# Delta-rule attention with a sparse FFN: a head's columns read in place, and the first inverse formed in two halves

## What was changed

`hc` and `hg` are gone, and so are the copies into them: GpSimd, ScalarE and VectorE read the head's columns in `cols` and `g_cols`. `turn_system` forms only the even columns of the transposed systems, all eight in one bank, and `first_inverse` masks those in one product. In a 2 x 2 block of the first inverse the odd column is that of the identity, and a new copy of ScalarE, `inverse_odds`, writes those columns from `ident16`.

```diff
-        hc = sb("hc", [P, 2, KINDS, NT, PV])
-        hg = sb("hg", [P, 2, 2, NT, PV], F16)
+        def head_cols(s):
+            return slice(head(s) * PV, head(s) * PV + PV)
+        def col(kind, s, t, p_):
+            h = head(s) * PV + p_
+            return cols[:, kind, blk(s) * TL + t, h:h + 1]
+        def over_tiles(ap):
+            return ap.unsqueeze(1).unsqueeze(1).broadcast_to([P, TL, PV, P])
+        def by_tiles(ap):
+            return ap.rearrange("p (t v) s -> p t v s", v=PV)
+        def evens(ap):
+            return ap.rearrange("p u (b h) -> p u b h", h=2)[:, :, :, 0]
+        def odds(ap):
+            return ap.rearrange("p u (b h) -> p u b h", h=2)[:, :, :, 1]
...
 GpSimd, decay_operand (masked_beta likewise, from cols[:, BETA])
-                    gp.tensor_tensor(g_le[:, part], le16[:].unsqueeze(1).broadcast_to([P, U, P]),
-                                     hg[:, par(s), part, ts].rearrange("p t v -> p (t v)").unsqueeze(2)
-                                     .broadcast_to([P, U, P]), ALU.mult).then_inc(sig("g_le"), 1)
+                    gp.tensor_tensor(by_tiles(g_le[:, part]), over_tiles(le16[:]),
+                                     g_cols[:, part, ts, head_cols(s)].unsqueeze(3).broadcast_to([P, TL, PV, P]),
+                                     ALU.mult).then_inc(sig("g_le"), 1)
...
 TensorE
+            even_ident = ident16[:].rearrange("p (b h) -> p b h", h=2)[:, :, 0]
             def turn_system(s):
                 need(pe, "a1", N(s) + 1)
                 for u in range(U):
-                    ins = m(bB[u // 4][:, (u % 4) * P:(u % 4) * P + P], a1[:, ring(s), u], ident16[:])
-                    if u % 4 == 3:
-                        ins.then_inc(sig("x0_ps"), 1)
+                    ins = m(bB[0][:, u * HP:u * HP + HP], a1[:, ring(s), u], even_ident)
+                ins.then_inc(sig("x0_ps"), 1)
...
             def level_rows(l, s):
                 if l == 0:
-                    need(pe, "iv", n * 2 + 2)
+                    need(pe, "iv", n + 1)
+                    need(pe, "io", n + 1)
...
 ScalarE
+            def inverse_odds(s):
+                n = N(s)
+                need(act, "h_ps", (n - 1) * 2)
+                A(odds(inv[:, ring(s)]), ident16[:].rearrange("p (b h) -> p b h", h=2)[:, :, 1].unsqueeze(1)
+                  .broadcast_to([P, U, HP]), ACT.Copy).then_inc(sig("io"), 1)
...
                     values_turned(1, s1)
+                    inverse_odds(s1)
...
                 if s2:
                     inverse_right(5, s2)
                 if s0:
                     last_tap(2, s0)
...
 VectorE
-            def head_columns(h, p_):
-                hs = slice(h * PV, h * PV + PV)
-                V.tensor_copy(hg[:, p_], g_cols[:, :, :, hs]).then_inc(sig("hc"), 1)
-                V.tensor_copy(hc[:, p_], cols[:, :, :, hs]).then_inc(sig("hc"), 1)
...
-                    need(dve, "eb", n - q)
-                    need(dve, "qs", (n - q) * 4)
-                    head_columns(head(s) + 1, to)
...
             def first_inverse(s):
-                for h in range(2):
-                    need(dve, "x0_ps", n * 2 + h + 1)
-                    V.tensor_tensor(inv[:, ring(s), 4 * h:4 * h + 4], grid(bB[h]),
-                                    mask[:, 0, :].unsqueeze(1).broadcast_to([P, 4, P]), ALU.mult).then_inc(sig("iv"), 1)
+                need(dve, "x0_ps", n + 1)
+                V.tensor_tensor(evens(inv[:, ring(s)]), bB[0][:].rearrange("p (u b) -> p u b", u=U),
+                                mask[:, 0].rearrange("p (b h) -> p b h", h=2)[:, :, 0].unsqueeze(1).broadcast_to([P, U, HP]),
+                                ALU.mult).then_inc(sig("iv"), 1)
```

More of the change, by code:

```diff
@@ L41 @@
 BETA, EG, NEGP, BSUF, KINDS = 0, 1, 2, 3, 4
+COLS_READY = 3
 QCOLS, ZCOL, OCOL, WCOLS = 512, 1024, 1536, 2048
@@ L376, in decay_operand @@
                 n = N(s)
-                need(pool, "hc", (head(s) + 1) * 2)
                 need(pool, "e_ps", n * 2)
+                if n == 0:
+                    pool.wait_ge(sig("g_cols"), 2)
                 ts = slice(blk(s) * TL, blk(s) * TL + TL)
                 for part in range(2):
-                    gp.tensor_tensor(g_le[:, part], le16[:].unsqueeze(1).broadcast_to([P, U, P]),
-                                     hg[:, par(s), part, ts].rearrange("p t v -> p (t v)").unsqueeze(2)
-                                     .broadcast_to([P, U, P]), ALU.mult).then_inc(sig("g_le"), 1)
+                    gp.tensor_tensor(by_tiles(g_le[:, part]), over_tiles(le16[:]),
+                                     g_cols[:, part, ts, head_cols(s)].unsqueeze(3).broadcast_to([P, TL, PV, P]),
+                                     ALU.mult).then_inc(sig("g_le"), 1)
             def queries_low(s):
@@ L401, in masked_beta @@
                 n = N(s)
-                need(pool, "hc", (head(s) + 1) * 2)
                 need(pool, "eb", n)
+                if n == 0:
+                    pool.wait_ge(sig("cols_ready"), COLS_READY)
                 ts = slice(blk(s) * TL, blk(s) * TL + TL)
-                gp.tensor_tensor(b_le[:], le[:].unsqueeze(1).broadcast_to([P, U, P]),
-                                 hc[:, par(s), BETA, ts].rearrange("p t v -> p (t v)").unsqueeze(2)
-                                 .broadcast_to([P, U, P]), ALU.mult).then_inc(sig("b_le"), 1)
+                gp.tensor_tensor(by_tiles(b_le[:]), over_tiles(le[:]),
+                                 cols[:, BETA, ts, head_cols(s)].unsqueeze(3).broadcast_to([P, TL, PV, P]),
+                                 ALU.mult).then_inc(sig("b_le"), 1)
             def decay_beta(s):
@@ L877, in body @@
                 if s1:
-                    need(pe, "vv", N(s1) * 2 + 2)
+                    need(pe, "vv", N(s1) * 2 + 1)
                     turn_system(s1)
@@ L889, in body @@
                 if s0:
-                    need(pe, "iv", N(s0) * 2)
+                    need(pe, "iv", N(s0))
                     turn_keys(s0)
@@ L894, in body @@
                 if s0:
-                    need(pe, "iv", N(s0) * 2)
+                    need(pe, "vv", N(s0) * 2)
                     turn_queries(s0)
@@ L978, in gate @@
                 if u == 0:
-                    pe.wait_ge(sig("iv"), STEPS * 2)
+                    pe.wait_ge(sig("iv"), STEPS)
                     pe.wait_ge(sig("pt"), STEPS)
@@ L1210, in first_scaled @@
                 need(act, "qs_ps", n)
+                if n == 0:
+                    act.wait_ge(sig("cols_ready"), COLS_READY)
                 for g in range(BG):
                     for p_ in range(PV):
-                        c_, t = (g * PV + p_) * P, blk(s) * TL + 2 * g
+                        c_ = (g * PV + p_) * P
                         A(us[:, c_:c_ + P], bS[0][:, c_:c_ + P], ACT.Copy,
-                          scale=hc[:, par(s), BSUF, t, p_:p_ + 1]).then_inc(sig("us"), 1)
+                          scale=col(BSUF, s, 2 * g, p_)).then_inc(sig("us"), 1)
             def first_kept(s):
@@ L1235, in query_part @@
                     for p_ in range(PV):
-                        c_, t = (g * PV + p_) * P, blk(s) * TL + 2 * g + 1
+                        c_ = (g * PV + p_) * P
                         A(qs[:, c_:c_ + P], bS[0][:, c_:c_ + P], ACT.Copy,
-                          scale=hc[:, par(s), EG, t, p_:p_ + 1]).then_inc(sig("qs"), 1)
+                          scale=col(EG, s, 2 * g + 1, p_)).then_inc(sig("qs"), 1)
             def second_kept(s):
@@ L1553, in _ @@
             decay_columns()
-            head_columns(0, 0)
             dve.wait_ge(sig("mask_done"), 8)
@@ L1665, in second_rest @@
                         V.scalar_tensor_tensor(rr[:, c_:c_ + P], bS[1][:, c_:c_ + P],
-                                               hc[:, par(s), NEGP, blk(s) * TL + t, p_:p_ + 1], v[:, ring(s), t, p_],
+                                               col(NEGP, s, t, p_), v[:, ring(s), t, p_],
                                                ALU.mult, ALU.add).then_inc(sig("rr"), 1)
```

## What the kernel has to compute

```python
def step(S, inp):
    q_t, k_t, v_t, b_t, d_t = inp
    Sk = jnp.einsum('bhi,bhipj->bhpj', k_t, S)
    dv = b_t[..., None] * (v_t - Sk)
    upd = jnp.einsum('bhi,bhpj->bhipj', k_t, dv)
    S = S * d_t[:, :, None, :, None] + upd
    o = jnp.einsum('bhi,bhipj->bhpj', q_t, S)
    return (S, o)
...
beta = jax.nn.sigmoid(jnp.einsum('btc,hc->bth', x, W_b))
dt = jax.nn.softplus(jnp.einsum('btc,hc->bth', x, W_a) + dt_bias)
decay = jnp.exp(-dt * jnp.exp(A_log))
```

## Baseline

| what | value |
|---|---|
| time, median of 3 runs | 2140.26 us (2139.37 to 2140.46) |
| the profiled execution's own time, and its span | 2142.45 us, 2140.7 us |
| TensorE busy (weight loads) | 2038.0 us, 95% (1686.3 us, 79%) |
| VectorE busy | 1954.9 us, 91% |
| ScalarE busy | 1632.9 us, 76% |
| GpSimd busy | 1404.1 us, 66% |
| mean granted TensorE clock | 0.982 of full |
| GpSimd, products for the decay, L381, x128 | 239.9 us, 1897 ns each |
| GpSimd idle before the key norm, L397, x64 | 222.9 us, until VectorE's L1583 |
| ScalarE idle before the last tap, L1118, x256 | 127.9 us, until TensorE |

### Profiler output for the unedited kernel

The page is one execution under the profiler, slowest core; times in us unless marked ns, Lnnn a source line. Parts: engine busy times, 40 slices in busy tenths (PEclk is TensorE's granted clock), DMA queues, the critical chain, the costliest instruction groups (busy, mean ns, idle before and its releaser), DMA issues. The chain is left out here.

```text
span 2140.7 us, 61867 instructions
## 1 busy us (share of the span) xinstructions
PE 2038.0 (95%) x23974; PEld 1686.3 (79%) x23974; DVE 1954.9 (91%) x3216; ACT 1632.9 (76%) x3275; POOL 1404.1 (66%) x896
## 2 busy tenths in 40 slices
PE   5699999999999999999999999999999999998898
PEld 4377888787888888888878888888888888887787
DVE  5689999999999999999999999999999999985998
ACT  3488888888888888888888888888888887885332
POOL 3367667677667777666777666777766677763352
PEclk7799999999999999999999999999999999998999
DMA  2000000000000000000000000000000000003000
GB/s 107 4 2 22 2 22 2 22 2 22 2 22 2 12 12 2 22 2 22 2 22 2 22 2 22 2 2 22 2 22 2 22 2 21 2 9 102 6 24 22
DMA packets 12403, 34.07 MB, mean 16 GB/s; under 512 B 1100, under 2 KB 9420, under 8 KB 9684
## 3 DMA queue, kind: packets, MB, share of 16 engines
q1 hardware_dynamic: 12116, 30.11, 4.0%
HBM read 27.99 MB, written 2.11 MB: 14 GB/s over the span
## 5 line engine op out<-in xcount | busy, mean ns | idle before, releaser
L1567 DVE SCALAR_TENSOR_TENSOR cc<-bank,wc,cc 128x510 f32<-128x510 f32 (+2 forms) x768 | 535.0, 738 | 3.2 <-ACT cc L1118 3.0
L539 PE MATMUL bank<-h,w 128*128 128x512 f16 (+1 forms) x1920 | 421.1, 360 | 4.7 <-DVE cc L1567 2.8
L1193 ACT ACTIVATE inv<-bank 128x512 f16<-128x512 f32 x384 | 231.5, 603 | 89.4 <-PE bank L539 84.4
L415 POOL TENSOR_TENSOR e_b<-ae,b_le 128x1024 f32<-128x1024 f32 x64 | 151.8, 2372 | 214.0 <-ACT ae L1183 214.0
L539 PEld LDWEIGHTS bank<-h,w 128*128 128x128 f16 x1920 | 174.7, 98 | 136.3 <-issue 7.3
L1646 DVE TENSOR_TENSOR yl<-bank,mask 128x512 f16<-128x512 f32 x384 | 263.6, 686 | 19.7 <-PE bank L539 18.0
L1118 ACT ACTIVATE cc<-bank,wc 128x512 f32<-128x512 f32 x256 | 176.1, 688 | 127.9 <-PE bank L539 127.8
L381 POOL TENSOR_TENSOR g_le<-le,hg 128x1024 f16<-128x1024 f16 x128 | 239.9, 1897 | 25.3 <-DVE hc L1522 25.3
L1197 ACT ACTIVATE invT<-bank 128x512 f16<-128x512 f32 x384 | 234.0, 609 | 27.4 <-PE bank L539 27.4
L539 PEld LDWEIGHTS bank<-inv,a 128*128 128x128 f16 x3584 | 186.8, 98 | 59.4 <-ACT inv L1193 18.2
L539 PE MATMUL bank<-inv,a 128*128 128x64 f16 (+1 forms) x3584 | 218.7, 197 | 3.2 <-ACT inv L1193 3.2
(11 more groups left out here) (214 smaller groups left out, 5339.3 us busy)
## 6 DMA issues: line engine op xcount, KB each, us to landing
w_raw<-in_wh SPq DMA_DIRECT2D x16, 1032.0 KB, 4.8
v<-in_x SPq DMA_DIRECT2D x4, 512.0 KB, 4.0
out<-sol SPq DMA_DIRECT2D x16, 128.0 KB, 1.7
w_raw<-in_wgate SPq DMA_DIRECT2D x1, 1024.0 KB, 4.7
cc<-in_wup SPq DMA_DIRECT2D x1, 1024.0 KB, 5.0
pt<-gate_store SPq DMA_DIRECT2D x2, 512.0 KB, 4.2
ae<-in_wdown SPq DMA_DIRECT2D x1, 1024.0 KB, 6.5
sol<-gate_store SPq DMA_DIRECT2D x2, 512.0 KB, 5.7
```

The costliest lines, as they stand in the source:

```text
L415: gp.tensor_tensor(e_b[:, :, 1:P + 1], e_raw, b_le[:], ALU.mult).then_inc(sig("eb"), 1)
L539: return mm(o_, l_, r_, start=start, stop=stop, skip_group_check=True)
L1193: A(lefts(inv[:, ring(s)], l), halves(bL[0], l), ACT.Copy).then_inc(sig("x_ready"), 1)
L1567: V.scalar_tensor_tensor(dst, src, wc[:, par(s), i, 3 - j:4 - j], dst, ALU.mult, ALU.add).then_inc(sig(f"conv{i}"), 1)
```

## Forecast, written ahead of the run

The prediction took TensorE and VectorE nearly together (95% and 91% busy) to bound the loop. It summed 2140 - 29 (copies) - 13 (turning) + 2 (ScalarE delays) = 2100 us, range 2088 to 2121.

## On the chip

The edit saved 1.5% of the run time.

| | before | after |
|---|---|---|
| time, median | 2140.05 us (2139.37 to 2140.46, 4 runs) | 2108.85 us (2104.22 to 2109.74, 4 runs) |
| ratio | | 0.985, interval 0.9833 to 0.9867 |
| span of the profiled execution | 2140.7 us | 2108.0 us |

What follows compares the result with a forecast made beforehand.

Steps and rivals of the forecast that it cites:

- the main term: At head changes, VectorE's column copies make TensorE wait about 1.9 us each; removing them saves 15 x 1.9 = 29 us.
- A second term: On TensorE, turning 8 products of 64 columns instead of 128 saves 0.2 us a step, 64 times, 13 us.
- the copies ahead of the loop: Removing the first head's column copies, made before the loop, saves up to 2 us more.
- the price of the 16-bit copy itself: On VectorE at a head change, one 16-bit column copy takes 2.35 us, so VectorE falls behind and TensorE waits.
- VectorE's 0.6 us a step: In the first inverse, one product of 512 replaces two; the time mostly becomes VectorE idle, at most a few us return.
- ScalarE's copy of the odd columns: A new copy of 512, about 0.6 us a step, fits before a wait with little room; 2 us added for delays.
- GpSimd's reads in place: GpSimd's products read the same number of elements through one more dimension; no cost expected.
- The strongest way that the prediction saw to a slower kernel: Strided reads double GpSimd's three products, 5.7 us a step more; unabsorbed 1.4 us in 64 steps gives about 2190; slower 0.04.

## Afterwards

### Why the prediction was right in sign and size, and where a term was off

The prediction was 2100 us, 40 less than before, in a range of 2088 to 2121; the kernel took 2108.85, 31.2 less. The forecast direction and range held, and so did the main term. A second term was sized at more than twice what came.

**The main cause: the column copies.** The prediction read 1.9 us for each head change from the step times, 15 of them, 29 us. This held. In the trace of before, the step with the copies and the one behind it took 2.0 us more than two plain ones, as VectorE fell behind and TensorE waited for it. With the copies removed and the inverse left as it was, the kernel took 2111.8 us, 31.5 less than the kernel before in the same set of runs (2143.27). Over 60 steps of the loop that one change brought 28.8 us of the whole change's 33.7. The prediction allowed up to 2 us more for the copies ahead of the loop, and left them out of its sum; the 16-bit one took 0.19 us there, and the first output sum starts at 136.34 us before and 136.39 after, so they brought nothing that shows.

**Why a copy of 64 elements cost so much.** The prediction took 2.35 us as the price of the 16-bit copy itself. Nearly all of it is a wait: the copy started 0.08 us after a 2.39 us product of GpSimd began, and ended 0.04 us after it, in all fifteen cases to within 0.01 us. With both copies kept, but issued where GpSimd was idle, the copy took 0.175 us and the kernel 2109.22 us. That the place decides is shown by this run. That GpSimd's product is what holds the copy rests on the ends that agree fifteen times, and fifteen times more in the kernel with the new inverse and the old copies, and on the medians (2.35 us beside the product, 0.175 away from it); no run moved or shortened the product itself. The Trainium skill, page "SBUF — State Buffer", section "Who interferes with whom", says that a VectorE copy in a mode with two ports and a GpSimd instruction share one pair of ports, and that the one that starts second is blocked for the whole of the other's instruction. The traces agree, with 2.35 us against 0.175, and none shows the ports themselves.

**Half of the turned columns: the term that was mis-sized.** The prediction gave 0.2 us for each of 64 steps, 13 us, because turning half the columns is shorter by that and TensorE sets a plain step. TensorE's part did shrink by 0.21 us: from the start of turning to the start of refining it was 0.44 us before and 0.23 after. But a plain step fell only from 28.64 to 28.55 us, about 5 us in 60 steps. With the new inverse alone and the copies kept the kernel took 2136.97 us, 6.3 less. The wrong step was to let TensorE alone set the length of a plain step and to see nothing right behind the turning. The fourth projection needs the bank that VectorE's last tap of the queries (a product of the convolution) reads, and VectorE, which worked without a pause there, ended that tap 0.06 us before the projection began. TensorE arrived 0.12 us early and waited: from refining to that projection it was 0.45 us before and 0.57 after. With one earlier tap product cut from 508 elements to 4, it was 0.45 us again and the step fell to 28.43 us, about the length that the prediction had assumed (28.65 less 0.2).

**VectorE's 0.6 us a step.** One product of the first inverse replaces two. The prediction let the saved time become idle time, and this held: the products ahead of it, not the first inverse, set the time of the last tap, and behind the inverse VectorE stood idle 0.52 us for the products of level 0, where the trace of before shows no idle time. With the new inverse alone VectorE's busy time fell by 40.4 us and the kernel's by 6.3.

**ScalarE's copy of the odd columns.** It took 0.79 us instead of the 0.6 taken for it, and cost nothing that shows: the idle time ahead of the next tap fell from 0.99 to 0.37 us, and the last transposed half of the inverse was done 0.40 us before its reader. No run took this copy away by itself; the 2 us that the prediction added for delays by it show nowhere in the step times, as the step fell to 28.43 us with the copy in place.

**GpSimd's reads in place.** A product for the decay took 1901 ns against 1897, as forecast. The strongest way that the prediction saw to a slower kernel, a doubling of its products, did not occur. The price given for it was off in its own terms as well: 5.7 us a step less 3.5 and 1 is 1.2 and not 1.4, which makes about 2177 us and not 2190.

**The sum, and what the ends of the program add.** Between the first output sum and the fourth last, 60 steps, the kernel gained 33.7 us: 28.8 by the copies and 4.8 by the inverse. The spans differ by 32.7, because the last three steps took 3.0 us more (90.46 after, 87.47 before) and the rest of the program 2.0 less. The windows over just these three steps show a lower granted clock of TensorE (the column behind the five busy times, as a share of full speed) beside the same number of matmuls. Before:

```profile
1884.54:1972.01 87.47, 74.64 (x894) 64.59 (x893) 63.85 (x108) 63.34 (x131) 46.60 (x38) 0.92 0.14 46
```

After:

```profile
1850.93:1941.39 90.46, 76.66 (x894) 66.27 (x893) 62.60 (x106) 64.38 (x133) 46.78 (x38) 0.89 0.14 45
```

In these steps TensorE is no longer fully busy (74.64 of 87.47 us before), and its granted clock falls to 0.50, the lower of its two levels (1.2 GHz), for some microseconds, at other moments in each trace (1955 to 1960 us before, 1920 to 1930 after). In the other traces the same three steps took 89.57 us at 0.88 (columns in place alone), 87.48 at 0.94 (the new inverse alone), 87.35 at 0.93 (the tap product cut short) and 85.38 at 0.96 (the copies issued earlier). So the two traces with the lowest clock are the two longest, and the one with the highest is the shortest. That the clock makes the 3 us is likely but not shown; no run held it fixed. The single runs of one kernel lie 5.5 us apart (2104.22 to 2109.74 of the changed one) to 8.4 (2136.67 to 2145.04 of the kernel before), so the ends can't be told finer than that, and the gains of the parts (31.5 and 6.3) don't add up to the 31.2 us of the whole. The distances between the steps do: in a round of four steps 2.04 us for the copies and 0.32 for the inverse make the 2.36 of both.

### What to carry to other kernels

- An instruction that takes many times what the same one takes elsewhere in the trace (2.35 us here against the 0.19 ahead of the loop) may be waiting for something that the semaphores don't show. Lay the other engines' instructions over it: a common end, as here of a VectorE copy and a GpSimd product, names the partner. Here it was enough to move it to where the partner is idle.
- When the engine that sets the pace gets shorter work, look at the next thing that it waits for and how much earlier that is ready. Here the tap was ready 0.12 us too late to let the whole 0.21 us through, as VectorE had no idle time ahead of it.
- The time of a cycle, read between the starts of an instruction that occurs once in it, tells the cost of what happens in every fourth cycle, here 2.0 us. The sum of busy time did not: VectorE lost 71.1 us of work and the span 32.7.

### What the runs showed of the hardware

- A VectorE copy of 128 x 64 16-bit elements between SBUF tensors took 0.175 us (median) with GpSimd idle, and 2.35 us when it started 0.08 us into a GpSimd product of 2.39 us. The Trainium skill, page "VectorE: DVE Perf Modes", section "Mode 2×_2P — use both read ports for one tensor", says that such copies with one source can take both read ports for the one tensor. No run here shows which mode the copy was in.
- A ScalarE copy of 128 x 512 elements within SBUF, each second 16-bit element read and each second one written, took 0.79 us; the copies of the same size from PSUM into `inv` took 0.60. VectorE's masked product of 512 elements that reads each second element of the mask and writes each second one of `inv` took 725 ns, against 681 for one with both in a row.
- A TensorE product whose moving operand is each second column of a 16-bit tensor ran at the pace of others: eight of 64 columns took 0.23 us from their start to that of the next group (1036.77 to 1037.00), as did eight whose 64 columns lie in a row, at the last level of the inverse, in the kernel before (1022.16 to 1022.39).
